# Layer 0 of a two-layer cross-attention kernel: value projections ahead of the weighted values in the last two steps of a pair

**Profile.** One profiled execution on the slowest core, in us unless ns is written; L12 is line 12 of the kernel. 1 busy time (PEld: TensorE's weight loads), 2 busy tenths in 40 slices (PEclk: granted clock), 3 DMA queues, 4 the chain that ended last, 5 costly groups with the idle time before them and its releaser, 6 DMA issues. The chain is left out here.

```text
span 912.1 us, 30183 instructions
## 1 busy us (share of the span) xinstructions
PE 825.5 (91%) x11592; PEld 726.9 (80%) x11592; DVE 590.6 (65%) x1265; ACT 493.0 (54%) x1065; POOL 344.5 (38%) x442
## 2 busy tenths in 40 slices
PE   5799998999989899899976799999999987759998
PEld 5488887887878788788875788888888876659997
DVE  2577776776767677576533588888888864344552
ACT  1255554554555455555432467777777763435552
POOL 2214344242344233344233266566665652211111
PEclk9999999999999999999985699999999985569999
DMA  5211110111100111100012000000000000000001
GB/s 164 52 32 32 32 32 4 32 32 31 32 14 22 33 32 32 33 9 7 5 35 80 1 15 11 14 7 14 7 9 13 9 15 3 1 1 12 24 23 36
DMA packets 31736, 22.59 MB, mean 25 GB/s; under 512 B 13776, under 2 KB 30800, under 8 KB 31632
## 3 DMA queue, kind: packets, MB, share of 16 engines
q1 hardware_dynamic: 31632, 21.04, 8.2%
HBM read 18.67 MB, written 2.10 MB: 23 GB/s over the span
## 5 line engine op out<-in xcount | busy, mean ns | idle before, releaser
L408 DVE TENSOR_REDUCE nmax<-banks 128x4 f32<-128x1024 f32 x128 | 156.6, 1223 | 74.9 <-PE banks L533 74.6
L333 ACT ACTIVATE pt<-banks 128x1024 f32<-128x1024 f32 x128 | 131.2, 1025 | 129.1 <-PE banks L574 129.1
L590 PE MATMUL banks<-vw,pt 128*64 128x65 f32 x4096 | 149.0, 226 | 0.0
L590 PEld LDWEIGHTS banks<-vw,pt 128*64 128x64 f32 x4096 | 131.1, 139 | 17.4 <-issue 0.7
L568 PE MATMUL banks<-qh,ch 64*128 64x256 f32 x512 | 92.4, 332 | 12.9 <-issue 12.5
L568 PEld LDWEIGHTS banks<-qh,ch 64*128 64x128 f32 x512 | 54.4, 187 | 46.5 <-issue 43.4
L574 PE MATMUL banks<-nm,first_row 64*128 64x256 f32 x512 | 79.5, 282 | 0.0
L572 PE MATMUL banks<-ql,ch 64*128 64x256 f32 x512 | 79.3, 281 | 0.0
L570 PE MATMUL banks<-qh,cl 64*128 64x256 f32 x512 | 79.1, 281 | 0.0
L319 ACT ACTIVATE qh<-banks,qbias 128x512 fp32r<-128x512 f32 x64 | 44.1, 689 | 58.4 <-PE banks L521 58.4
L233 POOL TENSOR_TENSOR rstd<-veps,neghalf 128x2 f32<-128x2 f32 x16 | 11.3, 705 | 159.1 <-DVE veps L392 159.1
(11 more groups left out here) (241 smaller groups left out, 2369.3 us busy)
## 6 DMA issues: line engine op xcount, KB each, us to landing
xd<-in_x SPq DMA_DIRECT2D x32, 128.0 KB, 2.8
cd<-in_ctx SPq DMA_DIRECT2D x32, 128.0 KB, 2.7
xp<-in_x SPq DMA_DIRECT2D x16, 128.0 KB, 2.0
ctx_tokens<-in_ctx SPq DMA_DIRECT2D x16, 128.0 KB, 2.0
w_raw<-in_L_xattn_w SPq DMA_DIRECT2D x2, 1024.0 KB, 7.0
out<-mlp_result SPq DMA_DIRECT2D x8, 256.0 KB, 2.1
nm<-nmaxt SPq DMA_DIRECT2D x64, 4.0 KB
w_qkv_raw<-in_L_xattn_w_qkv SPq DMA_DIRECT2D x1, 768.0 KB, 4.7
```

Of the source, the lines that this page charges most:

```text
L333: nc.scalar.activation(pt[:, slot:slot + 2].rearrange("p e t q -> p e (t q)"), T, ACT.Exp).then_inc(s_exp, 1)
L408: nc.vector.tensor_reduce(out=nmax[:, n, :, j], in_=M.rearrange("p e (t k) -> p e t k", t=QT), op=ALU.max, axis=AX.X, negate=True).then_in ...
L590: last = mm(Y[d % 2][half * 64:half * 64 + 64, at:at + C0 + 1], pt[:, d % 2 * 2 + e, kt, queries:queries + 64], vw[:, p.par, n, kt, 2 * j ...
```

**Old kernel.**

| | before |
|---|---|
| median of 3 runs | 917.56 us (914.78 to 918.2) |
| the profiled execution | 913.84 us, span 912.1 us |
| TensorE matmul busy (PE) | 825.5 us (91%) |
| TensorE weight load busy (PEld) | 726.9 us (80%) |
| VectorE busy (DVE) | 590.6 us (65%) |
| ScalarE busy (ACT) | 493.0 us (54%) |
| GpSimd busy (POOL) | 344.5 us (38%) |

**Computes.**

```python
def _L0_xattn_ref(input, context, gamma, beta, Wq, bq, Wkv, bkv, Wo, bo):
    ...
    xn = (input - mu) * jax.lax.rsqrt(var + EPS)
    xn = xn * gamma[None, :, None] + beta[None, :, None]
    q = jnp.einsum('oc,ncs->nos', Wq, xn) + bq[None, :, None]
    kv = jnp.einsum('od,nds->nos', Wkv, context) + bkv[None, :, None]
    ...
    k, v = (kv[:, :h], kv[:, h:])
    scale = c ** (-0.25)
    att = jax.nn.softmax(jnp.einsum('nhqc,nhkc->nhqk', q * scale, k * scale), axis=-1)
    y = jnp.einsum('nhqk,nhkc->nhqc', att, v)
    y = y.transpose(0, 1, 3, 2).reshape(n, h * c, s)
    out = jnp.einsum('co,nos->ncs', Wo, y) + bo[None, :, None]
    return input + out
```

**Change tried.** In steps 6 and 7 of a pair the two calls of `project_v` move from the end of the step to the place between `scores_for_max` and `weigh`. Their waits move with them. No other engine's program changes.

```diff
@@ -609,6 +609,9 @@
                     scores_for_max(p.next(), d - 1)
                 if d == 0 and exists(p, 0) and exists(p, -1):
                     weigh(p.next(-1), 7)
+                if d >= 6 and exists(p, 1):
+                    for kt in (1, 0):
+                        project_v(p.next(), d - 6, kt)
                 if d >= 1 and exists(p, 0):
                     weigh(p, d - 1)
                 if d == 1 and exists(p, 0):
@@ -632,9 +635,6 @@
                     if exists(p, 2):
                         pe.wait_ge(s_veps, p.idx + 3)
                     transpose_max(p.next(), 0)
-                if d >= 6 and exists(p, 1):
-                    for kt in (1, 0):
-                        project_v(p.next(), d - 6, kt)
 
         pe.wait_ge(s_wot_ev, 2)
         step(Pair(-2, 0, -1))
```

**After the run.** The edit cost 0.89% of the run time.

| | before | after |
|---|---|---|
| median of 10 runs | 914.33 us (909.46 to 918.2) | 922.58 us (918.18 to 925.4) |
| profiled execution | 913.84 us, span 912.1 us | 922.58 us, span 920.8 us |
| first weighted values to last output transpose (layer 0) | 422.06 us (51.33 to 473.39) | 430.52 us (53.22 to 483.74) |

The ratio is 1.0089, with a 95% interval of 1.0065 to 1.0113: slower by 8.25 us. In the two profiles layer 0 alone is 8.46 us longer. The kernel before comes out 3.23 us lower here, over ten runs, than the 917.56 us of the first three.

The account below looks back on a forecast made before the run. TensorE was taken as bound by its own stream. About 0 from order plus 0 to 5 us at five jumps back, taken as 1 us, gave 918.5 us, range 914 to 923.5.

Parts of the forecast that it names:

- likeliest case: Whole kernel: time within 0.5% of before, chance 0.75; the point forecast was 918.5 us.
- No new wait for the moved projections: Steps 6 and 7: maximum written by 253.76, before 254.51; bank copies end at 257.45, before 258.12; so no added wait.
- The same number of changes between kinds of matmul costs the same: TensorE's blocks: row-split, column-split and whole-array matmuls change three times before and after; about 0 from order.
- Earlier copies on ScalarE are slack that nobody lacks, later weighted values hurt nobody: ScalarE copies projected values earlier, its exponential already waiting 0.55 us; weighted values end some 1.2 us later; about 0.
- The five jumps back get 0 to 5 us worse, taken as 1 us: Layer 0's loop over two pairs: perhaps 0 to 1 us more per jump, as the stream ends in short matmuls.
- slower end: At five jumps: a tail of 64 short matmuls delays each jump by the whole 1.15 us; time about 923.3 us.

**Why the prediction held in its range and missed in its likeliest case.**

The kernel became slower by 8.25 us (914.33 to 922.58), and the cause is what stands last in front of the loop's jump. The body used to end in four long projection matmuls; it now ends in 32 short ones, so less work is still running while the jump is made, and the idle at the five jumps grew from 12.5 to 16.8 us. In the traces a 16 KB packet on the instruction queue starts 2.8 to 3.3 us ahead of the first matmul behind every jump, in either order; at the jump shown, two projections still ran behind it before, and nothing did after. The clock also fell more often, behind five of five jumps instead of three, for 8.5 instead of 4.2 us. Moving the projections in that one step alone gave 1.0083 of the time before; moving them everywhere else gave 1.0007; with the pairs written out, so that nothing jumps, both orders took the same time (895.51 and 893.38 us).

- **No new wait for the moved projections: right.** The maximum and the bank copies were in time, and at steps 6 and 7 of the pair shown no idle stands in front of the moved blocks. Step 6 takes 3.59 us in either order.
- **The same number of changes between kinds of matmul costs the same: right.** Written out, layer 0 takes 405.07 us in the old order and 404.86 us in the new.
- **Earlier copies on ScalarE are slack that nobody lacks, later weighted values hurt nobody: right.** With every move but that in the last step of the body the kernel took 1.0007 of the time before (0.9969 to 1.0044).
- **The five jumps back get 0 to 5 us worse, taken as 1 us: wrong, and this is the step that failed.** The idle grew by 4.3 us, near the upper end. The forecast named the mechanism in its sentence on a slower end (a tail of short matmuls lets the jump start later), priced it there at 5.75 us, and took 1 us. With 16 short matmuls behind the projections the idle was no shorter than with 32 (18.1 against 16.8 us), so the projections had to stand nearer to the jump than that to hide it, and most of their run time was lost as cover, 0.86 us of 1.2 us at each jump.
- **The clock was left out of the sum.** The idle of 2.31 to 2.58 us already took the clock down at three of five jumps before, so a longer idle could cost more than its length. This term measured 4.3 us, as much as the idle itself, and with both the sum comes to 8.6 us.

The range of 914 to 923.5 us held 922.58, but by luck: it reached from 3.6 us below to 5.9 us above the 917.56 us known then, and the change measured 8.25 us. The time fell inside because the kernel before took 914.33 us over ten runs. The slower end that the forecast named, 923.3 us (5.75 us above 917.56), came near for the same reason, and by idle alone, where idle and clock had equal parts. The likeliest case, no change beyond 0.5%, had a chance of 0.75 and didn't happen; slower by over 0.5% had 0.17.

**What to carry to other kernels.**

When instructions inside a hardware loop are put in another order, look first at which of them end the body: here long matmuls covered a part of the jump, and short ones left it bare. Where an engine is the bottleneck and its loop jumps seldom, write its program out, if it fits: here that was worth 17 us on TensorE, twice what the order at the tail cost. And price an idle gap of TensorE with the matmuls behind it, by their count in a fixed stretch, since the busy share reads full at either clock.

**What the runs showed that was not expected.**

- **The clock falls are not in step with the length of the idle.** With idles of 2.25 to 2.60 us the clock fell behind six of ten jumps (two profiles), with 2.67 to 2.94 us behind one of five, with 3.19 to 3.77 us behind all fifteen (three profiles). So the kernel with one projection on each side of the weighted values, at 14.1 us of idle, was no slower than before.
- **The fall's length varies too.** With the projections in the middle of the weighted values the clock was 0.65 or 0.66 over the 9 us behind every jump, the first two steps there took 8.90 to 8.99 us in place of 6.28 us, and layer 0 took 437.83 us, 15.8 more than before. Its median is only 8 us above that of before; the profiled execution, at 924.78 us, was above the median, and in the profiles layer 1 took 433.6 us there and 438.7 us before (span less the start of the last output transpose). In the 60 us that begin 267 us behind that transpose the granted clock was 0.61 before and 0.68 there; that this makes up the whole 5 us isn't shown.
- **The start of layer 0 varies by itself.** TensorE's matmuls got faster at about 46.6 us in the profile before (a 512-column matmul from 0.63 to 0.39 us) and at about 52.0 us in the one after (two 256-column matmuls from 0.41 to 0.28 us), ahead of the first moved instruction that changes the order, and the first weighted values started 1.9 us later. It looks like a rise of the clock, but the profile's clock reads 1.00 throughout that stretch, so this isn't shown. That is why layer 0 is counted from the first weighted values.
